# Moving four tiles of x and the mean row behind the last output weight, and reordering sums and key splits around them

### Which function is being tuned?

```
# x: 1 x 8192 x 2048, 16 heads of 128
q, k, v = heads(x @ wq + bq), heads(x @ wk + bk), heads(x @ wv + bv)
scores = q @ k^T / sqrt(128) * mask    # mask: row i % 10 == 0 sees keys i..i+9
ctx = softmax(scores) @ v              # masked scores are 0, not -inf
x = layernorm(x + (ctx @ wo + bo))
# Hadamard feed-forward: int8 activations, ternary weights
def hbitlinear(x, w):
    xq = act_quant(fwht(x))            # per-row absmax, rounded to +-127
    wq = weight_quant(w)               # scale = mean(|w|), values -1, 0, 1
    return xq @ wq^T
h = square(relu(hbitlinear(x, w_up)))  # w_up: 4096 x 2048
x = layernorm(x + hbitlinear(h, w_down))
```

### What was edited?

The tiles 0, 1, 2 stay between output weights (after the weights 1, 4, 7 instead of 1, 3, 5); tiles 3 and 4, which stood after the weights 8 and 11, join tiles 5 and 6 behind the last weight. The mean row is transformed right after tile 3 and no longer after tile 5, and tile 0 is quantised and transposed before tile 6. In ScalarE's list, eight chunks of `w_up` are summed between output weights instead of six, and the sums behind them are dealt out anew. At the start, the first three weights of the keys are split before the queries' high half is made. The two last tiles are loaded after the last output weight.

```diff
-F_AFTER = (1, 3, 5, 8, 11)
-F_LOAD = (2, 4, 6, 9, 12, 14, 15)
+F_AFTER = (1, 4, 7)
+F_LOAD = (2, 4, 7, 10, 13)
+SUM_AT = (3, 6, 9, 11, 13)
...
-    return seq + [("f", 5), ("f", 6)]
+    return seq + [("f", 3), ("m", 0), ("f", 4), ("f", 5), ("f", 6)]
...
                 if kind == "o" and n in F_LOAD:
...
+                    tile_of_x(F_LOAD.index(n))
+            tile_of_x(5)
+            tile_of_x(6)
...
-                    gp.wait_ge(p_z.sem, p_z[("f", 6), 3])
+                    gp.wait_ge(p_z.sem, p_z[("f", 5), 3])
...
             flip_band()
+            had(("f", 3))
+            had(("m", 0))
+            had(("f", 4))
             had(("f", 5))
-            had(("m", 0))
+            flipq(0)
             had(("f", 6))
-            flipq(0)
+            flipq(1)
             had(("z", 7))
-            flipq(1)
             wsum(0)
...
+            low_item(("k", 0))
             for k in range(4):
                 ve.wait_ge(p_at.sem, p_at["qt", k])
...
+            low_item(("k", 1))
             ve.wait_ge(a_at.sem, a_at["qh"])
...
+            low_item(("k", 2))
...
-            low_item(("f", 5))
-            butterfly(("f", 4), fx[4])
+            low_item(("f", 3))
+            butterfly(("f", 2), fx[2])
...
             low_mean()
+            low_item(("f", 4))
             for k in range(4):
                 add_band(k)
-            low_item(("f", 6))
-            butterfly(("f", 5), fx[5])
+            butterfly(("f", 3), fx[3])
+            low_item(("f", 5))
             ve.wait_ge(d_bp.sem, d_bp["all"])
             butterfly(("m", 0), fm)
             residual(0)
+            biggest(0)
+            butterfly(("f", 4), fx[4])
+            low_item(("f", 6))
+            norm(0)
             z7 = slot_of(("f", 7))
             low(halves(("z", 7))[1][:, :], z7[:, :], ("z", 7))
-            biggest(0)
-            norm(0)
+            butterfly(("f", 5), fx[5])
+            norm(1)
             butterfly(("f", 6), fx[6])
-            norm(1)
             butterfly(("z", 7), fx[7])
...
-            far(0, 26)
+            far(0, 23)
+            for h in range(3):
+                high(("k", h))
+            far(23, 26)
...
                     sums(1)
-                if it == ("o", 13):
+                elif it[1] in SUM_AT:
                     sums(1)
-            high(("f", 5))
-            blocks(("f", 4))
+            high(("f", 3))
+            blocks(("f", 2))
             sums(2)
             mean_high()
+            sums(1)
+            high(("f", 4))
+            blocks(("f", 3))
+            sums(1)
+            high(("f", 5))
+            blocks(("m", 0))
             sums(2)
+            blocks(("f", 4))
+            moments(0)
             high(("f", 6))
+            sums(1)
+            root(0)
             query_high()
             blocks(("f", 5))
-            sums(2)
-            blocks(("m", 0))
-            sums(2)
-            moments(0)
+            sums(1)
+            moments(1)
+            ints(0)
+            sums(1)
+            root(1)
             blocks(("f", 6))
             sums(1)
-            root(0)
-            moments(1)
-            sums(1)
-            ints(0)
-            root(1)
-            sums(1)
+            ints(1)
+            sums(2)
             blocks(("z", 7))
-            sums(1)
-            ints(1)
             sums(NFCH)
```

More of the change, by code:

```diff
@@ L64, in _outs @@
             seq.append(("f", F_AFTER.index(h)))
-    return seq + [("f", 5), ("f", 6)]
+    return seq + [("f", 3), ("m", 0), ("f", 4), ("f", 5), ("f", 6)]
 ITEMS = _items()
-SPLITS = [i for i in ITEMS if i[0] in "ktxv"] + _outs() + [("m", 0), ("z", 7)]
+SPLITS = [i for i in ITEMS if i[0] in "ktxv"] + _outs() + [("z", 7)]
 class Sig:
@@ L437, in sync_prog, with tile_of_x @@
             d_c.dma(sp.dma_start(out=mask[:, :], in_=mask_d), "all")
+            def tile_of_x(t):
+                if t >= 2:
+                    sp.wait_ge(v_s.sem, v_s["f", t - 2])
+                d_f[t % 2].dma(sp.dma_start(out=xts[t % 2][:, :],
+                                            in_=xo_d[t]), ("f", t))
             weights = {"q": wq_d, "k": wk_d, "v": wv_d, "o": wo_d}
@@ L800, in wsum @@
                 seen_by[2] = (v_w, ("tot", m))
-            for it in _outs()[:-2]:
+            for it in _outs()[:-5]:
                 if it[0] == "o":
@@ L970, in vector_prog @@
             for h in range(NH):
-                low_item(("k", h))
+                if h >= 3:
+                    low_item(("k", h))
                 if h >= 1:
@@ L1563, in scalar_prog @@
             for h in range(NH):
-                high(("k", h))
+                if h >= 3:
+                    high(("k", h))
                 if h >= 1:
@@ L1694, in blocks @@
                                        ACT.Copy), (it, g))
-            done = [("f", t) for t in range(6)] + [("m", 0), ("f", 6),
-                                                   ("z", 7)]
+            done = [("f", t) for t in range(4)] + [("m", 0)] + \
+                [("f", t) for t in range(4, 7)] + [("z", 7)]
             had_before = dict(zip(done, [None] + done))
@@ L1710, in query_high @@
                 se.wait_ge(v_z.sem, v_z["z7", 3])
-                se.wait_ge(p_z.sem, p_z[("f", 5), 3])
+                se.wait_ge(p_z.sem, p_z[("f", 4), 3])
                 a_s.up(se.activation(halves(("z", 7))[0][:, :],
```

### What did one profiled run look like?

How to read it: one execution, slowest core, us unless ns; L and a number is a source line. 1 busy time by engine, 2 the same in 40 slices (tenths; PEclk the granted TensorE clock), 3 DMA queues, 4 the chain that set the end, 5 groups by cost and what they waited for, 6 DMA issues and landing times.

```text
span 1349.4 us, 21688 instructions; the slowest of 8 cores (1334.2 to 1349.4 us)
## 1 busy us (share of the span) xinstructions
PE 994.9 (74%) x7475; PEld 649.8 (48%) x7475; DVE 810.9 (60%) x1120; ACT 792.5 (59%) x1034; POOL 136.6 (10%) x243
## 2 busy tenths in 40 slices
PE   2773555556566666766367778999999999999995
PEld 1222454456556522233144555767776654444442
DVE  0001767558874456578476776786778899454234
ACT  2334888568775655457677785767665642324731
POOL 1101011110000000000132321000000000000000
PEclk9897777668788887889688888999999999999998
DMA  8999899999869997775687995887974743845214
GB/s 271 335 339 305 269 329 331 296 296 284 213 195 329 337 317 268 267 285 197 218 270 249 333 319 194 291 295 237 301 275 150 242 156 118 319 156 187 95 82 168
DMA packets 63531, 341.33 MB, mean 253 GB/s; under 512 B 7728, under 2 KB 7984, under 8 KB 34352
## 3 DMA queue, kind: packets, MB, share of 16 engines
q0 software_dynamic: 32368, 200.03, 43.3%
q1 hardware_dynamic: 31056, 139.91, 31.9%
HBM read 322.61 MB, written 17.83 MB: 252 GB/s over the span
## 4 chain that ended last, share of the span: by engine, by line
PE 41%; DMA 23%; DVE 12%; ACT 11%; issue 11%; DVEq 0%; ACTq 0%; POOL 0%; SPq 0%; POOLq 0%
PE pb L898 16%; DMA mem<-x_far 14%; PE pb L832 11%; PE pb L847 6%; DVE mem L926 4%; DMA mem<-xo_t 3%; DMA mem<-wv 3%; ACT mem L1545 3%; PE pb L760 2%; ACT mem L1531 2%; DMA mem<-wup 2%; PE pb L614 2%; ACT mem L1672 2%; PE pb L618 1%; PE pb L616 1%
## 5 line engine op out<-in xcount | busy, mean ns | idle before, releaser
L614 PE MATMUL pb<-mem 128*128 128x104 bf16 (+3 forms) x992 | 206.2, 255 | 164.6 <-DVE mem L926 156.9
L832 PE MATMUL pb<-mem 128*128 128x256 bf16 x2048 | 254.0, 284 | 33.5 <-ACT mem L1672 29.3
L926 DVE SCALAR_TENSOR_TENSOR mem<-mem 128x2048 bf16<-128x2048 f32 (+2 forms) x82 | 176.8, 2164 | 139.5 <-ACT mem L1545 139.0
L832 PEld LDWEIGHTS pb<-mem 128*128 128x128 fp8e4 x2048 | 206.1, 102 | 77.6 <-issue 38.7
L898 PE MATMUL pb<-mem 128*128 128x512 fp8e4 x1024 | 221.5, 379 | 0.0
L616 PE MATMUL pb<-mem 128*128 128x104 bf16 (+3 forms) x992 | 206.4, 256 | 0.0
L618 PE MATMUL pb<-mem 128*128 128x104 bf16 (+3 forms) x992 | 206.0, 255 | 0.0
L614 PEld LDWEIGHTS pb<-mem 128*128 128x128 bf16 x992 | 118.0, 119 | 181.5 <-issue 174.6
L1545 ACT ACTIVATE mem<-mem 128x2048 bf16<-128x2048 f32 (+2 forms) x81 | 145.1, 1802 | 83.3 <-DMA mem<-xo_t 26.5
L1531 ACT ACTIVATE mem<-mem 128x1440 f32<-128x1440 f32 x80 | 112.1, 1403 | 109.2 <-DMA mem<-x_far 109.2
L1672 ACT ACTIVATE mem<-mem 128x2048 fp8e4<-128x2048 f32 x64 | 127.3, 1993 | 75.4 <-DVE mem L1178 70.8
(11 more groups left out here) (148 smaller groups left out, 1116.6 us busy)
## 6 DMA issues: line engine op xcount, KB each, us to landing
mem<-wdn POOLq DMA_DIRECT2D x64, 1024.0 KB, 7.0
mem<-wup POOLq DMA_DIRECT2D x62, 1024.0 KB, 9.8
mem<-x_far POOLq DMA_DIRECT2D x80, 720.0 KB, 9.6
mem<-wup_park SPq DMA_DIRECT2D x96, 256.0 KB, 4.8
mem<-wq SPq DMA_DIRECT2D x16, 1024.0 KB, 12.2
mem<-wk_t SPq DMA_DIRECT2D x16, 1024.0 KB, 10.4
mem<-wv SPq DMA_DIRECT2D x16, 1024.0 KB, 9.0
mem<-wo SPq DMA_DIRECT2D x16, 1024.0 KB, 9.8
```

Source lines behind the costliest of these rows:

```text
L614: te.matmul(out, lh, rh, start=first, stop=False, skip_group_check=skip)
L832: mm = te.matmul(pb[b][:, 0:256], ups[n % 4][:, cc * 128:(cc + 1) * 128], xq[:, q * 4096 + cc * 256:q * 4096 + cc * 256 + 256], start=(cc ...
L926: v_s.up(ve.scalar_tensor_tensor(dst, src, 1.0, halves(it)[0][0:dst.shape[0], 0:dst.shape[1]], AX.bypass, AX.subtract), it)
```

### How fast was the old version?

| what | value |
|---|---|
| time, median of 3 | 1354.82 us (1354.36 to 1355.83) |
| profiled execution: time, span | 1350.93 us, 1349.4 us |
| busy: PE, PEld, DVE, ACT, POOL | 74%, 48%, 60%, 59%, 10% of the span |
| moved | 341.33 MB, mean 253 GB/s |
| shares of the chain that ended last | PE 41%, DMA 23%, DVE 12%, ACT 11%, issue 11% |

### Faster or slower?

Change in run time: -0.56%.

| | before | after |
|---|---|---|
| time, median | 1355.32 us | 1348.20 us (1345.19 to 1349.61) |
| ratio, 95% interval | | 0.9944 [0.9920, 0.9969]; 7.1 us less by the medians |
| profiled execution: time, span | 1350.93, 1349.4 us | 1349.61, 1348.1 us |
| busy: PE, PEld, DVE, ACT, POOL | 74, 48, 60, 59, 10% | 74, 48, 60, 59, 10% |
| span, mean of the eight cores | 1342.9 us | 1336.1 us |

One of the four executions of the kernel before, at 1409.12 us, fell in a slower state of the chip; the ratio leaves it out, and the other three have a median of 1354.82 us.

The account below looks back on a forecast made before the run. The prediction saw no engine full between the output weights, but a circle of waits among VectorE, SyncE's tile loads and transforms. Its terms, -18 + 16 - 12 - 3 = -17 us, about four fifths kept, gave 1341 us, range 1327 to 1356.

Parts of the forecast that it names:

- Between the weights, 18 us less: Between the output weights: two tiles leave the circle of waits, each saving about its load's wait, 9 us; 18 us less.
- Behind the weights, 16 us more: Behind the last output weight: two tiles come back, each costing only VectorE's split and butterfly, 8 us; 16 us more.
- At the end, 12 us less: From the last tile's blocks to the last sum, 20.3 us: three sums, not six, and buffers free earlier; 12 us less.
- At the start, 3 us less: Start: three early key splits let TensorE start some 3 us sooner, while three far chunks are held back; 3 us less.
- The discount: Whole sum, -17 us: about four fifths kept, since gains in one list tend to meet a wait in another.

### Why the prediction came out as it did

The change made the kernel 7.1 us faster by the medians (ratio 0.9944, interval 0.9920 to 0.9969); forecast were 14 us, 1341 us, with a range that held 1348.2. The main cause of the gain is that transfers which stood idle between the output weights are now used: the stretch moves the same 31.4 MB as before, but at 320 and no longer 281 GB/s, and takes 98.2 and no longer 111.7 us. What it gains is largely paid back behind the weights (15.4 us more), and the wait for the scale shrinks by 7.6 us. Two parts of the change can each use these idle transfers. One takes tiles 3 and 4 out from between the weights (the mean row stood behind them before, and tiles 1 and 2 only moved on by one and two weights). With early key splits in both kernels, on one chip, that part brought the stretch from 112.6 to 94.3 us, while the work behind the weights grew from 55.7 to 71.9 us; with a slightly shorter wait for the scale (17.7 to 15.7 us) this is 4.2 us less. The other part, two more sums of `w_up` between the weights, in which I saw the largest net gain, made the kernel before 5.2 us faster, but gave nothing on top of the tiles that these runs can resolve. The early key splits give some 3 us more.

*Between the weights, 18 us less.* I gave each of two tiles the wait for its load, 9 us. Measured with the tiles moved and no sums' loads added: 112.6 to 94.3 us, 18.3 us less. The size held, in part by luck. ScalarE stood idle in this stretch for a tile or its transform for 43.7 us with the old places and for 11.1 with the new, so far more than two loads' waits went; but for output weights it stood idle for 10.7 and then for 28.0 us (means of the cores). What I did not see is what the stretch would be bound by afterwards: the DMA engines, which from 490 to 575 us went from 0.80 to 0.86 busy to 0.96 to 1.00 over the eight cores. From there on megabytes cost time. Nor did I count that the two last tiles' loads leave the stretch too: it moved 31.4 MB with the old places and 29.3 with the new. At the 311 GB/s reached there these 2.1 MB are worth some 7 of the 18 us, by my estimate; no run moved the loads alone.

*Behind the weights, 16 us more.* At 8 us per tile for VectorE's split and butterfly; measured 16.2 us more on that chip, and 15.4 between the traces of the kernels before and after. VectorE's busy time behind the weights grew by 14.6 us (44.0 to 58.6), 7.3 per tile. Right; the wait of 1.6 us for the band's way to memory, which the last tile's load now holds up, was not in the sum.

*At the end, 12 us less.* Here the prediction's step failed, twice. First in size: I counted three sums fewer behind the last tile and chunks that land early, and took 12 of the 20.3 us from the last blocks to the end of the last sum. Measured, that time fell to 12.1 us (655.26 to 667.34), 8.2 less, and in the mean of the cores the gap from the last Hadamard product to the scale fell by 7.6 us (17.3 to 9.7). The three sums left still wait for their chunks, since the last chunks go into three buffers, which earlier sums, standing in ScalarE's list among the tiles' work, set free only then: the last chunk's load went out at 655.93 us, when the sum before the last blocks was done, and took 9.08 us. Second, a term was missing: two sums moved forward take two loads of 1 MB with them, into the place that the two tiles' loads had left. With the tiles moved, the two sums lengthened the stretch between the weights from 94.3 to 99.7 us and shortened the end from 15.7 to 9.4 us; the whole from the first output weight to the scale was 181.8 us without them and 181.2 with them. That it is the loads and not ScalarE's time is shown by the 94.3 us themselves: there two passes as long as the sums (1894 ns each) stood in the same places of ScalarE's list, without a load; with neither sums nor passes, on another chip, the stretch took 92.8 us. Nor does ScalarE wait for a chunk anywhere in this stretch.

So tiles and sums are two ways to use the same idle transfers, and which of them counts as the cause hangs on the order in which they are added. In the kernel before, with the tiles left alone, two more sums between the weights made it 5.2 us faster (0.9962, interval 0.9941 to 0.9983): the stretch was 116.3 us, where the kernel with old tiles and old sums took 112.6 on another chip, and the end fell to 10.3 us. Tiles and early splits without the sums gave 0.9952 and 0.9947 in two runs; the whole gave 0.9944 and 0.9939. The whole is less than its parts together: 3.0 us from early splits alone and 5.2 from sums alone would already make 8.2, the tiles not yet counted, and the whole, on the chip of the early splits, gave 8.3.

*At the start, 3 us less.* I let the first three key weights be split earlier so that TensorE starts sooner. In the kernel before, these early splits alone gave 0.9978 (0.9963 to 0.9994), 3.0 us; without them the rest of the change gave 0.9974 (0.9953 to 0.9995). The output weights start 2.2 us earlier with them (486.8 against 488.9 and 489.2 us without, on one chip). I expected the far chunks to be held back, and they were: the queries' high half came at 136.32 us and no longer at 133.46, and still the first product with a key weight started at 139.2 and no longer at 141.2 us in the mean of the cores, 28.7 us after the queries' products were done, not 33.0.

*The discount.* I kept four fifths of the sum, expecting some gain to meet a wait in another list. The end is such a wait, for chunks; the rest of the loss is a stretch whose transfers are full. Together they were larger than the discount: 18 + 12 + 3 - 16 = 17 us became 7.1, mostly by the 4.4 us that the end gave less and the 5.4 us that the sums' loads took.

The Trainium skill, in "HBM Reference", Specifications (TRN2), gives each of two cores that stream from one memory at once a share of about 358 GB/s. The traces agree over a long window: from 490 to 575 us of a second execution of the change, on another chip, the eight cores moved 316 to 339 GB/s at shares of 0.96 to 1.00, and none reached it. In the 9 to 11 us before the scale of the kernel after they moved 331 to 401 GB/s, so over so short a time the share did not bind here; whether the paired core streamed at the same moment, no row shows. "DMA: Bandwidth & Descriptors", Queues, rings and completion order, in the Trainium skill, says that an engine goes round its queues packet by packet. No run here tests it: that an output weight's load took a median of 11.9 us beside six chunks' loads and 13.0 beside eight would follow from other ways of sharing too.

Open: whether the sums add one or two microseconds to the tiles (0.9947 without, 0.9939 with them, intervals of 0.002 to either side), and whether the tiles add anything to early splits and sums, which were not run together without them. The mean row's new place and the earlier quantising of tile 0 were not tried by themselves.

### What carries over to other kernels?

Before work or loads are moved into a stretch, read its transfer share, and read it again after the first move: here the stretch between the weights went from 0.81 to 0.93 of its time (281 to 320 GB/s), and once the tiles had left, two more loads of 1 MB made it 5.4 us longer. Two changes that each gain alone (5.2 and about 4 us) need not gain together when both spend the same idle time, so give each a term for what it takes from the other. In a stretch that is full, the bytes set the time (29.3 MB in 94.3 us, 31.4 MB in 99.7 us); look for the idle transfers next to it (0.52 behind the weights) and for the buffers that keep loads from starting there. And ask which transfer a moved load now stands in front of: here the band's way to memory, which took 4.6 us, then took 11.65.

### What was not expected of the hardware?

An output weight of 1 MB took a median of 9.8 us from issue to landing in the kernel before and 12.3 us after, and the two other runs with moved tiles and all eight sums gave 12.7 and 12.5 us. It is not the full transfers alone that slow a load: with the tiles moved and no chunk added, at shares of 0.94 to 1.00 from 490 to 575 us, the median was 10.8 and 11.1 us, and with the early splits alone, at 0.80 to 0.86, it was 10.8. What goes with the slower loads is the two chunks more in flight, though chips or executions alone differ by 1 us (9.8 before, 10.8 with the early splits on another chip). The waits in the chain (12.68 and 14.54 us) grow although the stretch gets shorter. By the chain alone the weights look like the new culprit; the share of transfers says that the whole stretch is.
